# Moving weight setup into the first pass of a three-stage kernel, and folding a bias into a spare channel

## The chip, the cores and the metric

One core of one Trainium2 chip runs the whole program. Its engines work in parallel and are joined by semaphores: TensorE (PE, matmuls; its weight loads are PEld), VectorE (DVE), ScalarE (ACT), GpSimd (POOL), and SyncE (SP), which here issues every DMA. The metric is the device time of one execution in microseconds; lower is better. TensorE's granted clock is told as a share of 2.4 GHz, so 0.50 is its lower level of 1.2 GHz.

## What is computed

`x` is 8 images of 128 channels by 96 × 96 pixels, float32. The reference adds a mixer's output and then a mixture of experts:

```python
def mixer(x, W_in, b_in, dw_w, dw_b, gamma, beta, W_out, b_out):
    uv = x @ W_in.T + b_in
    u, v = jnp.split(uv, 2, axis=-1)
    u = silu(u)
    v = depthwise_conv7_along_the_sequence(v, dw_w) + dw_b
    y = u * silu(v)
    y = layernorm(y, eps=1e-5) * gamma + beta
    return y @ W_out.T + b_out

# four directions: rows, columns, and both reversed; their mean, back in image form
x = x + mean_of_4(mixer(seq(layernorm_over_channels(x))))
t = tokens(x)
n = layernorm(t)
probs = softmax(n @ router_w + router_b); top 2 of 8, normalised
t = t + sum_k top_p[k] * (n @ expert_w[k] + expert_b[k])
```

Tokens that are centred over their channels sum to zero, so the last of the 128 channels follows from the others: if the weights' last row is subtracted from all rows, that channel's place in the contraction is free and can carry a bias. The experts' stage does this in both kernels.

## The kernel before

The program has three stages that follow each other, each with one queue of instructions per engine written out by hand. There is no scheduler: the order of the calls in the loops is the order on the engine.

**`project_in`** (the first pass) runs 192 steps of 384 tokens, 24 steps an image. TensorE does in step t: the mean of chunk t (L272, fp32 against a 1/128 matrix), the variance of chunk t−1 (L280, into a row of a shared tile), the product of chunk t−42 (L300 to L307) and the spread of the roots of chunk t−40 (L289). The product gives u and v: a bias matmul of three bf16 rows (`ones_n` by `bu`, L300, for u alone; v's bias is part of the convolution's bias), and then 18 matmuls of 128 × 128 in f16, three products of high and low parts for each of three token groups and two outputs. DVE centres the tokens in place (L427), runs the chain of the roots once an image (a reciprocal over 384 columns among it, L437), multiplies with the spread root (L464), and copies u out of PSUM (L471). ACT squares, makes the high part (L356) and copies v out. POOL makes the low part (L261). SP loads the first three images in twelve transfers of 1152 KB (L200), then nine small ones that lay the bias parts into three rows (L223), then 16 pad rows of v (L225, L226), and then stores v and u of each step (L205, L208) from three output buffers each. The input weights are scaled and split on DVE in steps 1, 4 and 10.

**`mixer`** starts with a setup block of its own: SP loads seven small weights (L561 to L565), DVE and TensorE centre and scale W_out, and then TensorE lays the convolution's tap matrix `t_w` (a band matrix over positions, 48 columns of positions by 128 channels) with 48 × 4 one-row and seven-row fp32 matmuls (L673, L676), each slot copied out by ACT or DVE in turn. POOL fills `v_s` with ones there. After the block the main part runs 32 half-passes (8 images, 2 sequences, 2 halves) of 12 chunks. SP opens it by loading v and u of halves 0 and 1 chunk by chunk (L743, L775); a u load waits until ACT has made the silu of the chunk that holds its buffer. POOL copies the loaded v (L806, `v_t`) and takes powers for the roots (L813), ACT makes the silus (L908, L914) and normalises (L922), DVE does the statistics.

**`experts`** has a setup block too: four weight loads, the column load `zc` (L1111) and four row loads `zr`, then biases (L1126, L1127) into the last rows once DVE has subtracted the last row, spread by TensorE (L1147), from all; scaling and splitting on DVE. POOL fills two token buffers' last rows there (L1137, L1139). The main part runs 16 half-images of 36 tiles; POOL's sum of row and column results (L1516) opens it.

In the listing `done(...)` issues an instruction and waits until it has ended, and `At` is a position in the sequence of half-passes.

## Time and profile before

| | us |
|---|---|
| three runs | 4237.71, 4242.88, 4246.01 |
| median | 4242.88 |
| the profiled execution, device time | 4240.75 |
| its span, first to last instruction | 4238.8 |
| PE busy in it | 3252.2 (77%) |
| DVE busy | 3291.7 (78%) |
| ACT busy | 2602.0 (61%) |
| POOL busy | 2973.2 (70%) |
| mean granted clock of TensorE | 0.742 |

Busy shares are means over stages that differ. The first pass lasts until about 648 us, the mixer with its setup until 2426 us, and the experts take the rest. How to read the rows further below: a timeline has the start in us, the duration, engine, line, operation, and `out<-in`; `xN` is a run of N alike, and brackets at the end hold the idle time ahead and what ended it. A window has its length, then the busy time of each engine with its instructions in parentheses, then the granted clock, the DMA engines' mean busy share and GB/s.

### The profile page before, as it was taken

What the parts mean: (1) busy time and instruction counts of PE and PEld (TensorE: products, weight loads), DVE (VectorE), ACT (ScalarE), POOL (GpSimd) and SP (SyncE); (2) the same over time, 40 slices, a digit from 0 to 9 for tenths busy, and PEclk for the clock granted to TensorE, in tenths of its full rate; (3) what the DMA queues carried; (4) which work ended last, traced back from release to release, by engine and by line L of the source; (5) the groups of instructions that cost most, each with busy time, mean ns of one, the idle gap of its engine ahead of it and who ended that gap; (6) DMA issues with size and microseconds to landing.
All of it is one profiled execution on the core that took longest, in us unless ns stands there. A gap on an engine that the chain in (4) does not pass through costs nothing. (4 is left out here: it accounts for less than half of the span.)

```text
span 4238.8 us, 80009 instructions
## 1 busy us (share of the span) xinstructions
PE 3252.2 (77%) x22158; PEld 2134.8 (50%) x22158; DVE 3291.7 (78%) x7179; ACT 2602.0 (61%) x6579; POOL 2973.2 (70%) x3494
## 2 busy tenths in 40 slices
PE   8999988477777677777777557777878777777877
PEld 4666567366665566666666323333433333333333
DVE  4666631388888888888888758888888888888888
ACT  3555531477777777777777535556666555656665
POOL 1333320388888888888888847777877777777788
PEclk9999955555555555555555569999999999999999
DMA  4666540555555555555555232131323232223210
GB/s 180 203 204 203 152 120 16 122 149 148 148 149 146 149 148 147 151 145 150 147 148 148 95 114 102 63 109 65 113 68 111 69 111 69 104 68 111 68 38 34
DMA packets 708931, 507.20 MB, mean 120 GB/s; under 512 B 374118, under 2 KB 670503, under 8 KB 703272
## 3 DMA queue, kind: packets, MB, share of 16 engines
q1 hardware_dynamic: 708392, 501.11, 39.3%
q8 instruction: 205, 3.36, 0.3%
q14 instruction: 334, 2.74, 0.2%
HBM read 312.17 MB, written 188.77 MB: 118 GB/s over the span
## 5 line engine op out<-in xcount | busy, mean ns | idle before, releaser
L1482 ACT ACTIVATE part<-pair,gate 128x128 f32<-128x128 f32 x2304 | 655.7, 369 | 627.6 <-PE pair L1382 494.1
L864 PE MATMUL pair<-t_w,v_t 55*96 55x96 f32 x8192 | 850.7, 388 | 163.2 <-ACT sv L914 131.4
L864 PEld LDWEIGHTS pair<-t_w,v_t 55*96 55x96 f32 x8192 | 754.8, 268 | 255.5 <-ACT sv L914 160.9
L813 POOL TENSOR_TENSOR rstd<-var,mhalf 96x8 f32<-96x8 f32 x384 | 764.4, 1991 | 34.9 <-DVE var L987 19.1
L922 ACT ACTIVATE y_t<-y_t,rstd 96x128 f32<-96x128 f32 x1536 | 505.7, 405 | 344.2 <-POOL rstd L813 344.2
L1663 DVE SCALAR_TENSOR_TENSOR acc<-pair,gate,acc 128x128 f32<-128x128 f32 x1728 | 605.5, 350 | 61.9
L975 DVE TENSOR_TENSOR y_t<-sv,y_t 96x768 f32<-96x768 f32 x512 | 485.7, 966 | 171.4 <-ACT sv L914 158.0
L873 PE MATMUL bank<-ident,y_t 96*128 96x96 f32 x1536 | 350.9, 383 | 344.8 <-POOL y_t L822 327.4
L1534 POOL TENSOR_TENSOR part<-part 128x256 f32<-128x256 f32 x576 | 427.1, 742 | 197.8 <-ACT part L1482 194.4
L982 DVE BATCH_NORM_STATS2 stats<-y_t 96x6 f32<-96x256 f32 x1536 | 534.5, 406 | 0.0
L1382 PE MATMUL pair<-ew_hi,tok_hi 128*128 128x512 f16 x1152 | 460.2, 400 | 94.9 <-DVE acc L1663 83.0
L822 POOL TENSOR_TENSOR y_t<-y_t 96x512 f32<-96x512 f32 x384 | 399.1, 1039 | 182.2 <-ACT y_t L922 120.3
L261 POOL TENSOR_TENSOR h_lo<-hf_n,h_hi 128x384 f16<-128x384 f32 x192 | 180.7, 941 | 455.6 <-ACT h_hi L356 455.6
L1382 PE MATMUL pair<-ew_lo,tok_hi 128*128 128x512 f16 x1152 | 460.9, 400 | 0.0
L1382 PE MATMUL pair<-ew_hi,tok_lo 128*128 128x512 f16 x1152 | 460.1, 399 | 0.0
L873 PEld LDWEIGHTS bank<-ident,y_t 96*128 96x128 f32 x1536 | 238.5, 218 | 424.7 <-POOL y_t L822 305.5
L914 ACT ACTIVATE sv<-pair 96x768 f32<-96x768 f32 x512 | 407.5, 796 | 52.7 <-PE pair L864 52.7
L996 DVE TENSOR_TENSOR y_t<-y_t,rstd 96x512 f32<-96x512 f32 x384 | 347.9, 906 | 52.9 <-POOL rstd L813 39.0
L806 POOL COPY v_t<-v_s 119x512 f32<-119x512 f32 x384 | 259.3, 684 | 159.1 <-DMA v_s<-v_tokens 159.1
L1540 POOL TENSOR_TENSOR fin<-part,acc 128x128 f32<-128x128 f32 x576 | 271.0, 471 | 126.3 <-DVE acc L1663 65.0
L1660 DVE TENSOR_SCALAR acc<-pair,gate 128x128 f32<-128x128 f32 x576 | 198.9, 345 | 176.9 <-PE pair L1382 144.1
L1536 POOL TENSOR_TENSOR part<-part 128x128 f32<-128x128 f32 x576 | 293.4, 509 | 45.2
(248 smaller groups left out, 6684.6 us busy)
## 6 DMA issues: line engine op xcount, KB each, us to landing
v_s<-v_tokens SPq DMA_DIRECT2D x768, 96.0 KB
u_s<-u_tokens SPq DMA_DIRECT2D x384, 192.0 KB, 2.6
xc<-in_x SPq DMA_DIRECT2D x32, 1152.0 KB, 6.4
v_tokens<-o_v SPq DMA_DIRECT2D x192, 192.0 KB, 2.1
u_tokens<-o_u SPq DMA_DIRECT2D x192, 192.0 KB, 2.4
z_cols<-zt SPq DMA_DIRECT2D x192, 192.0 KB, 2.8
z_rows<-zt SPq DMA_DIRECT2D x192, 192.0 KB, 2.7
zc<-z_cols SPq DMA_DIRECT2D x8, 4608.0 KB, 14.6
```

The lines of the kernel that those rows point to most:

```text
L813: nc.gpsimd.tensor_tensor(rstd[0:LINE, n % 3, :, :], var[0:LINE, n % 3, :, :], mhalf[0:LINE, 0:1].unsqueeze(2).to_broadcast([LINE, CH, 2]) ...
L822: nc.gpsimd.tensor_tensor(y[:, :, :, 0], y[:, :, :, 0], y[:, :, :, 1], ALU.add).then_inc(s_z, 1)
L864: mm = nc.tensor.matmul(out[:, :, c, :], v_t[VR * r:VR * r + VK, k % 2, o, :, c], t_w[VR * r:VR * r + VK, o * CB + c, :].rearrange("p (m d ...
L873: mm = nc.tensor.transpose(bank[n % 4][:, j * LINE:(j + 1) * LINE], y_t[0:LINE, k % 2 * HL + n * CH + j, :, 0], ident[0:LINE, 0:LINE])
L914: nc.scalar.activation(sv[0:LINE, o % 2, :, :, :].rearrange("p m r k -> p r m k"), pair[o % 2][0:LINE, :, 0:CB * 2 * HL].rearrange("p r (m ...
L922: ins = nc.scalar.activation(y, y, ACT.Copy, scale=rstd[0:LINE, n % 3, j, 0:1])
L975: nc.vector.tensor_tensor(y, sv[0:LINE, o % 2, :, :, :].rearrange("p m r (c d) -> p m (r c) d", d=2), u, ALU.mult).then_inc(s_y, 1)
L982: ins = nc.vector.bn_stats(stats[0:LINE, n % 2, j, :], y_t[0:LINE, k % 2 * HL + n * CH + j, :, :].rearrange("p c d -> p (c d)"))
L1382: mm = nc.tensor.matmul(o, a[:, p, ts], b[:, es, :].rearrange("p e c -> p (e c)"), start=(k == 0), stop=(k == 2))
L1482: last = nc.scalar.activation(part[:, s % PR, e, :], pair[1][:, s % 2, e * C:(e + 1) * C], ACT.Copy, scale=gate[:, p, s, 4 + e:5 + e])
L1534: nc.gpsimd.tensor_tensor(p[:, 0:2, :], p[:, 0:2, :], p[:, 2:4, :], ALU.add).then_inc(s_pl, 1)
L1663: last = nc.vector.scalar_tensor_tensor(out=a, in0=pair[0][:, t % 2, e * C:(e + 1) * C], scalar=gate[:, p, t, e:e + 1], in1=a, op0=ALU.mul ...
```

## The change

Five things are done together.

1. **Bias of u in the spare channel.** The rows 96 to 127 of `h_hi` are filled once with the scale, and only channels 0 to 126 are written afterwards; `h_lo` has zero there. From every input weight the last column is subtracted, and the last column becomes u's bias. The bias matmul, its nine transfers and its split on DVE are gone. Its place on TensorE in the steady step:

Before, TensorE in a steady step; `pair` is a PSUM tile, `h_hi` the high part of the normalised tokens:

```order
L272 MATMUL bank<-xc,mean_w 128x384 [waits x_centred]
L280 MATMUL bank<-sq_n,var_sel 96x384 [waits x_squared]
L300 MATMUL pair<-bu,ones_n 128x384 [waits v_copied,u_copied,h_low_done]
L305 MATMUL pair<-win_hi,h_hi 128x128
L307 MATMUL pair<-win_hi,h_hi 128x128
```

After, TensorE at the same place:

```order
L335 MATMUL bank<-xc,mean_w 128x384 [waits x_centred]
L343 MATMUL bank<-sq_n,var_sel 96x384 [waits x_squared]
L365 MATMUL pair<-win_hi,h_hi 128x128 [waits v_copied,u_copied,h_low_done]
L367 MATMUL pair<-win_hi,h_hi 128x128
L365 MATMUL pair<-win_lo,h_hi 128x128
```

The waits of L300 now stand at the first product matmul, and nothing is between it and the variance matmul.

2. **All weight setup in the first pass.** The experts' and the mixer's weights are loaded behind the twelve image loads, and their small matmuls and DVE steps are hung into steps 9 to 34 of the first pass. The experts' first matmuls come behind step 10:

After, TensorE at steps 10 and 11 (`t_raw` holds the expert weights for now; `rw_last` is the router's last row):

```order
L335 MATMUL bank<-xc,mean_w 128x384 [waits x_centred]
L343 MATMUL bank<-sq_n,var_sel 96x384 [waits x_squared]
L388 MATMUL pair<-t_raw,ones_f 128x512 [waits expert_weights_loaded]
L388 MATMUL pair<-t_raw,ones_f 128x512
L389 MATMUL pair<-rw_last,ones_f 128x8
L335 MATMUL bank<-xc,mean_w 128x384 [waits x_centred]
```

Before, no matmul stood between the variance of one step and the mean of the next there. The new wait is for four loads that SP issues behind the image loads.

3. **Tap matrix by transfers.** The 192 + 192 tap matmul passes and 48 copies are gone. DVE lays the taps as seven rows; POOL clears `t_raw`; 96 transfers of 7 × 128 and two of 1 × 96 × 64 lay them shifted by a row each; POOL copies the result into `t_w` in eight pieces at its steps 30 to 37.

Before, SP from the first image loads to the pad rows (`pad_v` are v's pad rows):

```order
L200 DMA xc<-in_x 128x2304 x11
L223 DMA bu<-bu_part 1x16x8 [waits input_weights_dve_step]
L223 DMA bu<-bu_part 1x16x8 x8
L225 DMA v_tokens<-pad_v 3x128
```

After, SP behind the pad rows until the first stores:

```order
L277 DMA t_raw<-taps 7x128 [waits tap_rows_cleared,input_weights_dve_step]
L277 DMA t_raw<-taps 7x128 x47
L279 DMA t_raw<-cb_row 1x96x64
L277 DMA t_raw<-taps 7x128 x48
L279 DMA t_raw<-cb_row 1x96x64
L241 DMA v_tokens<-o_v 128x3x128 [waits v_copied]
L244 DMA u_tokens<-o_u 128x3x128 [waits u_copied]
```

The nine bias transfers went; eleven weight loads, two bias-row loads and these 98 transfers came in, all ahead of the first store. The 98 wait for POOL's fill and for DVE's step 23.

4. **The mixer's opening.** Its block of setup is gone; SP waits only for POOL's fill of `v_s`. SP loads half 0 chunk by chunk, then all of v of half 1, then the first of half 2, and then all of u of half 1. ACT makes the silu of u of half 1 in the first four steps of the first half-pass, three in each.

Before, SP in the loads of half 1 (`v_s`, `u_s` are the load buffers):

```order
L743 DMA v_s<-v_tokens 6x8x64
L775 DMA u_s<-u_tokens 96x512 [waits silu_u_done]
L743 DMA v_s<-v_tokens 48x8x64 [waits v_chunk_laid_out]
L743 DMA v_s<-v_tokens 6x8x64
L743 DMA v_s<-v_tokens 48x8x64
L743 DMA v_s<-v_tokens 6x8x64
L775 DMA u_s<-u_tokens 96x512 [waits silu_u_done]
```

After, SP at the end of those loads:

```order
L834 DMA v_s<-v_tokens 48x8x64 [waits v_chunk_laid_out]
L834 DMA v_s<-v_tokens 6x8x64
L834 DMA v_s<-v_tokens 48x8x64
L834 DMA v_s<-v_tokens 6x8x64
L840 DMA v_s<-v_tokens 48x8x64 [waits v_chunk_laid_out]
...
L847 DMA v_s<-v_tokens 3x64
L866 DMA u_s<-u_tokens 96x512 [waits silu_u_done] x12
```

No v load of half 1 stands behind a u load of half 1 any more.

5. **The experts' opening.** The setup block is gone; SP's first transfer is the column load, then row groups and x pieces in turn. POOL's two constant fills stand behind its first twelve sums, and ACT and DVE wait for them before the first token pieces.

The diff, cut to its core:

```diff
-                sp.dma_start(bu_row[:, :], b_uv[0:1, :]).then_inc(s_w, 16)
+                sp.dma_start(bu_col[:, :], b_uv[0, :].rearrange("(c a) -> c a", a=1)).then_inc(s_w, 16)
...
-                sp.wait_ge(s_wd, BU_STEPS)
-                for k in range(3):
-                    for j in range(TJ):
-                        sp.dma_start(bu3[k:k + 1, j, :], bu_part[:, k, :]).then_inc(s_b3, 16)
...
+                sp.dma_start(ew.rearrange("p (e c) -> p e c", e=E), g["expert_w"].rearrange("e d c -> d e c")).then_inc(s_ex, 16)
+                sp.dma_start(ew_last.rearrange("p (e c) -> p e c", e=E),
+                             g["expert_w"][:, C - 1:C, :].rearrange("e d c -> d e c")).then_inc(s_ex, 16)
...
+                sp.wait_ge(s_wd, EX_SHIFTED)
+                sp.dma_start(ew[C - 1:C, :], g["expert_b"].rearrange("(a e) c -> a (e c)", a=1)).then_inc(s_eb, 16)
+                sp.dma_start(rw[C - 1:C, :], g["router_b"].rearrange("(a e) -> a e", a=1)).then_inc(s_eb, 16)
+                sp.wait_ge(s_wd, PAD_STEPS)
...
+                sp.wait_ge(s_wd, MX_TAPS)
+                sp.wait_ge(s_tz, 1)
+                for r in range(2):
+                    for m in range(HL):
+                        sp.dma_start(t_raw[VR * r + m:VR * r + m + TAPS, 2 * m:2 * m + 2, :], taps[:, r, :, :]).then_inc(s_td, 16)
+                    row = VR * r + VW
+                    sp.dma_start(t_raw[row:row + 1, :, :], cb_row[:, r:r + 1, :].to_broadcast([1, 2 * HL, C // 2])
+                                 ).then_inc(s_td, 16)
                 for t in range(G):
...
-                done(nc.gpsimd.memset(ones3[:, :], 1.0))
+                done(nc.gpsimd.memset(h_hi[96:128, :, :], H_SCALE))
+                done(nc.gpsimd.memset(h_lo[96:128, :, :], 0.0))
...
+                pool.wait_ge(s_wd, EX_DONE)
+                nc.gpsimd.memset(raw, 0.0).then_inc(s_tz, 1)
                 for t in range(G):
                     pool.wait_ge(s_hh, t + 1)
-                    nc.gpsimd.tensor_tensor(h_lo[:, t % HR, :], hf[:, t % NHF, :], h_hi[:, t % HR, :], ALU.subtract
-                                            ).then_inc(s_hl, 1)
+                    nc.gpsimd.tensor_tensor(h_lo[0:C - 1, t % HR, :], hf[0:C - 1, t % NHF, :], h_hi[0:C - 1, t % HR, :],
+                                            ALU.subtract).then_inc(s_hl, 1)
+                    if TAP_STEP <= t < TAP_STEP + 8:
+                        if t == TAP_STEP:
+                            pool.wait_ge(s_td, 16 * 2 * (HL + 1))
+                        ns = slice(8 * (t - TAP_STEP), 8 * (t - TAP_STEP) + 8)
+                        nc.gpsimd.tensor_copy(t_w[:, ns, :], t_raw[:, :, ns].rearrange("p m n -> p n m")).then_inc(s_tw, 1)
+                pool.wait_ge(s_tw, 8)
 
...
-                        pe.wait_ge(s_b3, 16 * 3 * TJ)
-                        pe.wait_ge(s_wd, IN_STEPS)
-                    nc.tensor.matmul(u_bank[:, 0:TB], ones3[:, :], bu3[:, :, :].rearrange("p j c -> p (j c)"),
-                                     start=True, stop=False, skip_group_check=True)
+                        pe.wait_ge(s_wd, SETUP_STEPS)
...
+                    if t == 10:
+                        ex_last_rows()
+                    if t == 16:
+                        ex_largest()
+                    if t == 18:
+                        ex_factors()
+                    if t == 22:
+                        mx_natural()
+                    if t == 25:
+                        mx_bias()
+                    if t == 27:
+                        mx_mean()
+                    if t == 30:
+                        mx_largest()
+                    if t == 33:
+                        mx_factors()
...
+                    if t == LAG:
+                        pe.wait_ge(s_wd, SETUP_STEPS)
...
+                    done(nc.vector.tensor_copy(last_col[:, :, :], win_n[:, :, C - 1:C]))
+                    for k in range(2):
+                        done(nc.vector.tensor_scalar(win_n[:, k, :], win_n[:, k, :], last_col[:, k, :], None, ALU.subtract))
+                    done(nc.vector.tensor_copy(win_n[:, 0, C - 1:C], bu_col[:, :]))
...
+                def ex_shift():
+                    dve.wait_ge(s_ex, 16 * 4)
+                    dve.wait_ge(s_wp, 3)
+                    for n in range(2):
+                        half = ew[:, n * 4 * C:(n + 1) * 4 * C]
+                        done(nc.vector.tensor_tensor(half, half, area[n], ALU.subtract))
+                    done(nc.vector.tensor_tensor(rw[:, :], rw[:, :], u_bank[:, 0:E], ALU.subtract))
+                    assert step[0] == EX_SHIFTED
...
-                    if t == 10:
+                    if t == 9:
                         split()
+                    if t == 11:
+                        ex_shift()
+                    if t == 14:
+                        ex_max_rows()
+                    if t == 17:
+                        ex_factor_row()
+                    if t == 19:
+                        ex_split()
+                    if t == 21:
+                        mx_rows()
+                    if t == 23:
+                        mx_taps()
+                    if t == 26:
+                        mx_gamma()
+                    if t == 28:
+                        mx_centred()
+                    if t == 31:
+                        mx_factor_row()
+                    if t == 34:
+                        mx_split()
...
-                for hh in range(2):
-                    for n in range(HCH):
-                        load_v(hh, n)
-                        load_u(hh, n)
+                sp.wait_ge(s_one, 1)
+                for n in range(HCH):
+                    load_v(0, n)
+                    load_u(0, n)
+                for n in range(HCH):
+                    load_v(1, n)
                 load_v(2, 0)
+                for n in range(HCH):
...
+                        if s < ZOUT and first:
+                            for n in range(3 * s, 3 * s + 3):
+                                u_out(At(0, 1), 1, n)
...
-                for n in range(HCH):
-                    u_out(At(0, 1), 1, n)
...
-                for b in range(2):
-                    for p in range(XG):
-                        load_x(b, p)
+                load_zc(sp, 0)
+                for k in range(ZG):
+                    load_zr(sp, 0, k)
+                    if k < XG:
+                        load_x(0, k)
+                for p in range(XG):
...
+                    if s - ZS == KC:
+                        constants()
```

## Rows read from the trace of the kernel before

**Rows 1.** Windows by stage: busy PE, PEld, DVE, ACT, POOL; clock, DMA share, GB/s.

```profile
76.26:507.00 430.74, 422.25 (x3558) 265.70 (x3557) 274.39 (x518) 235.13 (x452) 141.53 (x149) 1.00 0.63 190
507.00:648.19 141.19, 115.50 (x884) 83.42 (x883) 53.96 (x100) 49.03 (x90) 39.20 (x44) 0.57 0.42 126
648.19:750.34 102.15, 87.41 (x402) 84.96 (x402) 15.88 (x57) 9.21 (x24) 3.69 (x10) 0.50 0.01 1
750.34:840.00 89.66, 28.20 (x298) 27.12 (x300) 26.24 (x45) 35.86 (x59) 28.35 (x35) 0.61 0.66 134
...
2426.28:2461.55 35.27, 6.97 (x18) 3.66 (x18) 10.71 (x26) 0.00 (x0) 16.29 (x12) 0.50 0.55 216
```

**Rows 2.** Timeline of TensorE, one steady step: start us, duration us.

```profile
302.22 0.81 PE L272 MATMUL bank<-xc,mean_w 128*128 128x384 f32 x2
302.86 0.81 PE L280 MATMUL bank<-sq_n,var_sel 128*96 128x384 f32 x2
303.60 0.33 PE L300 MATMUL pair<-bu,ones_n 3*128 3x384 bf16 x1
303.87 0.23 PE L305 MATMUL pair<-win_hi,h_hi 128*128 128x128 f16 x1
```

**Rows 3.** Line 437, the reciprocal of an image's roots.

```profile
L437 DVE RECIPROCAL vr_n<-vr_n x8: 2541/2542/2543, 55.2 to 523.2; 96x384 f32<-96x384 f32 x8
```

**Rows 4.** Timeline of TensorE at the first pass's end.

```profile
641.80 0.47 PE L300 MATMUL pair<-bu,ones_n 3*128 3x384 bf16 x1 [0.76 <-DVE o_u L471]
642.21 0.29 PE L305 MATMUL pair<-win_hi,h_hi 128*128 128x128 f16 x1
```

**Rows 5.** The line of u's copy on DVE, 640 to 645 us.

```profile
L471 DVE TENSOR_SCALAR o_u<-pair,scales x2: 616/616/617, 641.1 to 644.3; 128x384 f32<-128x384 f32 x2
```

**Rows 6.** Timeline of SP, from 645 us.

```profile
648.19 0.35 SPq L561 DMA_DIRECT2D y_t<-in_L_conv_W_out  x1
```

**Rows 7.** Timeline of SP, from 749 us.

```profile
750.35 1.82 SPq L743 DMA_DIRECT2D v_s<-v_tokens  x4
```

**Rows 8.** Timeline of POOL in the mixer's opening.

```profile
809.77 0.61 POOL L806 COPY v_t<-v_s 119x512 f32<-119x512 f32 x1 [20.07 <-DMA v_s<-v_tokens]
...
827.13 1.65 POOL L813 TENSOR_TENSOR rstd<-var,mhalf 96x8 f32<-96x8 f32 x1
```

**Rows 9.** Timeline of POOL around the experts' start.

```profile
2427.09 7.77 POOL L1137 MEMSET tok_hi<- 32x9216 f16 x1
...
2461.56 15.68 POOL L1516 TENSOR_TENSOR zr<-zr,zc 128x384 f32<-128x384 f32 x12 [18.86 <-POOLq L1113]
```

**Rows 10.** Line 1111, the column load: issue to landing.

```profile
DMA to landing us min/median/max: 14.4/14.4/14.4
```

**Rows 11.** Timeline of DVE, first use of the first half-image's roots.

```profile
2498.08 0.20 DVE L1589 TENSOR_TENSOR vv<-vv 128x36 f32<-128x36 f32 x1 [0.41 <-ACT vv L1452]
```

**Rows 12.** One window behind the first image loads, columns of Rows 1.

```profile
36.00:40.00 4.00, 4.00 (x13) 1.83 (x12) 1.64 (x4) 1.57 (x3) 0.00 (x0) 1.00 0.21 66
```

**Rows 13.** Timeline of DVE, input weights' split at step 10.

```profile
26.62 0.15 DVE L407 COPY scales<-pair 128x3 f32<-128x3 f32 x1
...
29.64 0.42 DVE L421 TENSOR_TENSOR win_lo<-wf,win_hi 128x256 f16<-128x256 f32 x1
```

**Rows 14.** Timeline of TensorE in the experts' setup.

```profile
2430.91 3.78 PE L1147 MATMUL pair<-x,ones_row 1*128 1x512 f32 x4 [7.99 <-DMA rw_last<-in_L_ffn_router_w]
```

**Rows 15.** Windows, DVE alone: the sum over ten setup stretches.

```profile
sum 20.30, DVE 17.52; mean DVE 1.75
```

**Rows 16.** Line 300, whole span: duration ns min/median/max, first and last start.

```profile
L300 PE MATMUL pair<-bu,ones_n x192: 318/332/474, 77.6 to 641.8; 3*128 3x384 bf16 x192
```

**Rows 17.** Line 223, nine small transfers between on-chip buffers: issue and landing.

```profile
L223 SPq DMA_DIRECT2D bu<-bu_part x9: 576/589/642, 28.9 to 34.0; - x9
...
DMA to landing us min/median/max: 5.0/6.7/8.5
```

**Rows 18.** Line 225, pad rows to HBM: issue on SP.

```profile
L225 SPq DMA_DIRECT2D v_tokens<-pad_v x8: 272/272/457, 34.7 to 39.2; - x8
```

More of the change, by code:

```diff
@@ L184, in project_in @@
         s_out = [sem(f"uv_stored_{k}") for k in range(OR)]
+        raw = t_raw[:, :, :].rearrange("p m n -> p (m n)")
+        ew = raw[:, 0:E * C]
+        ew_neg = raw[:, E * C:2 * E * C]
+        ew_last = raw[0:1, 2 * E * C:3 * E * C]
+        area = [pair[k][:, 0, :] for k in range(2)]
         G = B * NTB
@@ L306, in product @@
                                              stop=(n == 2), skip_group_check=True)
-                            mm = nc.tensor.matmul(u_bank[:, j * C:(j + 1) * C], tok, ww[:, 1, :], start=False, stop=(n == 2),
+                            mm = nc.tensor.matmul(u_bank[:, j * C:(j + 1) * C], tok, ww[:, 1, :], start=(j == 0 and n == 0), stop=(n == 2),
                                                   skip_group_check=True)
@@ L323, in factors, with ex_last_rows, ex_largest @@
                     nc.tensor.matmul(v_bank[:, 0:3], ones_f[:, :], srow[:, :], start=True, stop=True).then_inc(s_wp, 1)
+                def ex_last_rows():
+                    pe.wait_ge(s_ex, 16 * 4)
+                    for n in range(2):
+                        nc.tensor.matmul(area[n], ones_f[:, :], ew_last[:, n * 4 * C:(n + 1) * 4 * C], start=True, stop=True)
+                    nc.tensor.matmul(u_bank[:, 0:E], ones_f[:, :], rw_last[:, :], start=True, stop=True).then_inc(s_wp, 1)
+                def ex_largest():
+                    pe.wait_ge(s_wd, EX_NATURAL)
+                    for n in range(4):
+                        mm = nc.tensor.matmul(area[0][0:1, n * C:(n + 1) * C], ex_max[:, n:n + 1], ident[:, :], start=(n == 0),
+                                              stop=True, skip_group_check=True)
+                    mm.then_inc(s_wp, 1)
@@ new lines, in mx_largest, with mx_factors @@
+                def mx_largest():
+                    pe.wait_ge(s_wd, MX_CENTRED)
+                    for n in range(2):
+                        mm = nc.tensor.matmul(area[1][0:1, n * C:(n + 1) * C], wo_max[:, n:n + 1], ident[:, :], start=(n == 0),
+                                              stop=True, skip_group_check=True)
+                    mm.then_inc(s_wp, 1)
+                def mx_factors():
+                    pe.wait_ge(s_wd, MX_FACTORS)
+                    nc.tensor.matmul(area[0][:, 0:2], ones_f[:, :], wo_row[:, :], start=True, stop=True).then_inc(s_wp, 1)
@@ new lines, in ex_factor_row @@
+                def ex_factor_row():
+                    dve.wait_ge(s_wp, 4)
+                    done(nc.vector.tensor_reduce(ex_q[:, 0:1], area[0][0:1, 0:2 * C], AX.X, ALU.max))
+                    done(nc.vector.tensor_reduce(ex_q[:, 1:2], area[0][0:1, 2 * C:4 * C], AX.X, ALU.max))
+                    done(nc.vector.tensor_scalar(ex_q[:, 0:2], ex_q[:, 0:2], TINY, None, ALU.add))
+                    done(nc.vector.reciprocal(ex_q[:, 2:4], ex_q[:, 0:2]))
+                    for n in range(2):
+                        done(nc.vector.tensor_scalar(ex_row[:, 2 * n:2 * n + 1], ex_q[:, 2 + n:3 + n], T_TOP, None, ALU.mult))
+                        done(nc.vector.tensor_scalar(ex_row[:, 2 * n + 1:2 * n + 2], ex_q[:, n:n + 1], 1.0 / (T_TOP * H_SCALE),
+                                                     None, ALU.mult))
+                    assert step[0] == EX_FACTORS
@@ new lines, in mx_factor_row @@
+                def mx_factor_row():
+                    dve.wait_ge(s_wp, 9)
+                    done(nc.vector.tensor_reduce(wo_q[:, 0:1], area[1][0:1, 0:2 * C], AX.X, ALU.max))
+                    done(nc.vector.tensor_scalar(wo_q[:, 0:1], wo_q[:, 0:1], TINY, None, ALU.add))
+                    done(nc.vector.reciprocal(wo_q[:, 1:2], wo_q[:, 0:1]))
+                    done(nc.vector.tensor_scalar(wo_row[:, 0:1], wo_q[:, 1:2], T_TOP, None, ALU.mult))
+                    done(nc.vector.tensor_scalar(wo_row[:, 1:2], wo_q[:, 0:1], 1.0 / (T_TOP * Z_SCALE), None, ALU.mult))
+                    assert step[0] == MX_FACTORS
@@ L839, in half_of @@
                         power(at, s)
+                nc.gpsimd.memset(v_s[:, :, :, :], 1.0).then_inc(s_one, 1)
                 for k in range(2):
@@ L1507, in _, with constants @@
             def _(pool):
+                def constants():
+                    nc.gpsimd.memset(rs[:, :, :], 0.0).then_inc(s_pc, 1)
+                    for e in range(E):
+                        nc.gpsimd.memset(order[:, e:e + 1], float(E - e)).then_inc(s_pc, 1)
+                    pool.wait_ge(s_pc, 1 + E)
+                    nc.gpsimd.memset(tok_hi[96:128, :, :], H_SCALE).then_inc(s_pc, 1)
+                    pool.wait_ge(s_pc, 2 + E)
+                    nc.gpsimd.memset(tok_lo[96:128, :, :], 0.0).then_inc(s_pc, 1)
+                    pool.wait_ge(s_pc, 3 + E)
                 def z_sum(at, h, n):
```

437 lines of the change are left out of this document (153 added, 284 removed).

## The prediction

> **What bounds the kernel now.** I read the windows by stage first, then the timeline inside each stage that the change touches. They show four different limits. In the first pass's long middle (76.26 to 507 us) TensorE is busy 422.25 of 430.74 us at full clock: it is the bound, and what leaves its queue there comes off the time. At that pass's end, 507 to 648 us, the clock is mostly at its lower level (mean 0.57) and TensorE is idle 26 of 141 us. Between 648.19 and 750.34 us lies the mixer's weight setup: DMA share 0.01, DVE busy 16 of 102 us, TensorE 87 at half clock. Nothing of the images moves there, so all of it is path. The same holds for the 35.27 us of the experts' setup, and the mixer's opening (89.66 us, no engine busy over 36) is a chain of waits [rows 1]. The two later main loops (840 to 2426, and from 2461 us on) are not touched.
>
> **Bias matmul, steady steps.** The variance matmul starts 0.64 us behind the mean matmul (both fp32, two passes), the bias matmul 0.74 behind the variance matmul, and the first product matmul 0.27 behind the bias matmul [rows 2]. So the bias matmul costs 0.27 us and a gap of 0.10. I take both, 0.37 us per step. If the gap belongs to the change from fp32 to 16-bit data it only moves to the product; and if moreover the 0.27 shrinks to the bare columns (384 at 2.4 GHz), 0.16 us is the low end. The stretch holds 150 products, those of steps 42 to 191, at 430.74/150 = 2.87 us each; 150 × 0.37 = 55.5 us (low end 150 × 0.16 = 24). Does DVE take over? It is busy 274.39 us there, 1.83 a step [rows 1], against a new step of 2.5. But one 2.54 us reciprocal per image [rows 3] holds up the centring behind it, and a faster TensorE runs into that sooner; I give back 0.7 us for each of 6 images, 4 us. Term: **+51**.
>
> **Bias matmul, the pass's end.** A mean clock of 0.57 over 141 us is some 20 us at full and 120 at half [rows 1]. A step at half clock takes 3.3 us [rows 5], so 36 of the 42 last steps are slow. There the bias matmul waits for DVE's copy of u, and the product starts 0.41 us behind it [rows 4]; with the bias matmul gone the wait stands before the product, and the loop from copy to copy is 0.41 us shorter. 36 × 0.40 + 6 × 0.26 = **+16** (columns alone: 36 × 0.32 + 6 × 0.16 = 12.5).
>
> **Mixer's setup.** From the first weight load at 648.19 to the first v load at 750.35 are 102.2 us [rows 6, 7]. Now SP waits there only for POOL's fill of `v_s`, one of POOL's ten instructions of 3.69 us together [rows 1]; with its semaphore some 2 us. Term: **+100** (98 to 100.5).
>
> **Mixer's opening.** POOL waited 20.07 us for `v_s` of half 1, since SP stood at a u load that waits for ACT, with v chunks queued behind it; eight v copies ran from 809.77 on, and the first rstd, behind them on POOL, started at 827.13 [rows 8]. Now the twelve v chunks of half 1 go first. A chunk costs SP four transfers, 1.82 us [rows 7], so the eight late ones are issued within 15 us of the wait's start at 789.7, the last by some 804.5, landed near 807, and POOL can reach rstd near 809: 18 us sooner. Against it, ACT's twelve u copies of half 1 move into the first half-pass, three in each of four steps, and the u loads are now what is queued last. I take **+13**, between 5 and 18.
>
> **Experts' setup.** The first z sum starts at 2461.56 [rows 9]. Now the column load is the stage's first transfer: issued at 2426.3, landed 14.4 us later [rows 10], and the first row group some 1.5 behind it: 2442.2. Term: **+19.5** (17 to 21). POOL's token constants, two fills of 7.77 us that hid under the load, now stand behind the twelve sums of 15.68 us: done by 2442 + 15.7 + 16.2 = 2474. The roots of the half-image, behind which the token pieces are wanted, came at 2498.08 [rows 11], 36.5 us behind the first sum, so 2478.7 now. Hidden with 4 us to spare; when the cover is gone it costs what it overshoots.
>
> **What the first pass pays.** *Expert row.* The matmuls of the last expert row, behind step 10, wait for four loads that SP issues behind all twelve image loads. The DMA share is down to 0.21 in the window from 36 to 40 us [rows 12], so they land near 40. Step 10 was reached at 26.6 [rows 13]. Its matmuls took 3.78 us at half clock [rows 14], which a TensorE that has stood still for 13 us may well show again. Step 11 so begins near 44, where it began at 26.7: −17.4. *Old split.* It ran from 26.62 to 30.06 [rows 13] and lost its bias half: +2.6. *DVE.* The ten new blocks were busy 17.5 us where they stood before [rows 15], some 20 with the gaps between them. I take 9 as lying in the slack of steps, 11 as holding the pass. *TensorE.* The experts' eighteen small matmuls took 6.97 us at half clock [rows 1], 3.78 of them told; with the mixer's alike, 6 us at half and 3 at full clock. *Clock and the four added instructions ahead of the weights:* 1. Sum: −17.4 + 2.6 − 11 − 3 − 1 = **−30**, between −18 (blocks all hidden) and −45 (all paid, and the clock low for longer).
>
> *SP.* Here a new wait could take the old one's place. The tap rows are ready when DVE is through step 23, near 75 us on the shifted scale. Then 98 transfers between on-chip buffers stand ahead of every store. The first product, at 77.6 before [rows 16], comes near 109; three output buffers carry it to some 113.3. So SP may take (113.3 − 75)/98 = 0.39 us for each. Two rows are near: the nine transfers between on-chip buffers, 0.59 us of issue and (34.0 − 28.9)/8 = 0.64 apart [rows 17], moved in pieces of 8 bf16; the pad rows, 3 × 128, 0.27 us of issue [rows 18]. A tap transfer is 7 × 128 fp32, in shape near to the pad rows: I take 0.31 to 0.36 us, done by 105 to 110. Cost 0; at 0.63 they end at 136.7 and cost 23.
>
> A landing of 5.0 to 8.5 us is what the nine show, but their issues stood 0.64 us apart, so they overlapped [rows 17]. The Trainium skill, *DMA: Bandwidth & Descriptors*, "Rules for kernel authors", speaks against this part of the change: many small transfers should be coalesced, since under 64 KB one pays mostly overhead. [...]
>
> *POOL.* The fill of 128 × 6144 and eight tap copies go into POOL's idle time (busy 141.53 of 430.74 us in the steady stretch [rows 1]); the copies have two steps of lead. Cost 0 to 5, taken as 0.
>
> **Sum.** 51 + 16 + 100 + 13 + 19.5 − 30 = 169.5. The profiled execution took 4240.75 us, 2 us below the median of the runs shown, 4242.88. 4240.75 − 169.5 = 4071.3, against the median 4073.4; I predict **4072**.
>
> **Rivals.**
> *A, SP pays 0.63 us a transfer*, as for the nine: the stores wait 23 us, 4095. For: the same kind of buffers at both ends. Against: pieces of 16 bytes there, rows of 512 here. 8%.
> *B, only the columns are saved:* steady 24 − 2, end 12.5, so 32.5 less gain, 4104. For: nothing shows to which side the gap of 0.10 belongs. Against: 0.27 from bias to product [rows 2]. 7%. The Trainium skill, *TensorE: Matmul & The Clock Gate*, "Wait — 56ns, not 53.3ns?", spaces back-to-back matmuls by N/2.4 GHz + 2.5 ns, 0.163 us for 384 columns; the trace has 0.27 and does not agree.
> *C, the first pass pays double*, −60 for −30: all blocks paid, and the clock at its lower level until the products begin. 4102. 7%.
> *D, the clock holds in the pass's end:* steps of 2.35 us instead of the 2.87 that a slow one takes then, 36 × 0.9 = 33 us more, 4038. Against: less work for TensorE, not more. 4%.
> *E, slower: the transfers go one at a time.* Were each paid to its landing before the next can be issued, they last 98 × 6.7 = 657 us by the nine's median [rows 17], from 75 to 732, and hold all stores, so TensorE stops at its third product: 619 us of stand against 170 of gain, near 4690. It turns slower than before from (113.3 + 170 − 75)/98 = 2.1 us a transfer. Against: the issue spacings above. 2%.
>
> **Chances and range.** Forecast 72%, A 8, B 7, C 7, D 4, E 2. The unknown costs around the forecast (first pass −18 to −45, opening 5 to 18, experts 17 to 21, bias terms) give 4045 to 4095; 4110 takes in B and C; D, E and the forecast's tails stay out. Range 4045 to 4110. About 0.2% (8 us) is what a measurement of this kernel can tell from no change: faster 0.97, same 0.01, slower 0.02.
>
> **What would show it.** In the new windows and timelines: a steady step of 2.5 us with variance to product 0.64 to 0.74 apart; step 11 of the first pass near 44 us, first product near 109; the 98 issues 0.31 to 0.36 us apart and ended before the fourth product; no stretch with a DMA share of 0.01 behind the pass, and the first v load within 3 us of its end; rstd of the opening 18 us sooner on its stage's scale; the first z sum 16 us behind the mixer's end. I am wrong if the issues are over 0.39 us apart, if a steady step is over 2.65 us, or if the fills of the token buffers are waited for.

## The result, and the profile after the change

The changed kernel takes 4074.48 us (median, 4073.54 to 4077.08); the kernel before, timed beside it, 4240.94 us (4237.71 to 4246.01). The ratio is 0.9607, with a 95% interval of 0.9591 to 0.9624. 4072 was predicted. The time lies in the stated range and within 3 us of the forecast, but that it comes so close is luck: two steps of the prediction missed by over 30 us each, in opposite directions.

Windows of the changed kernel. Each ends at an event: the first product, the last variance matmul, the last copy of u, the first v load, the first `y_t<-sv` of the second half, the mixer's last transform on POOL, the first z sum, the end. Columns: length, then busy us (instructions) of PE, PEld, DVE, ACT and POOL, PE clock, DMA share, GB/s.

```profile
0.00:110.70 110.70, 77.74 (x219) 36.69 (x220) 52.99 (x136) 25.73 (x47) 11.17 (x19) 0.88 0.35 137
110.70:529.40 418.70, 373.16 (x3449) 266.77 (x3447) 275.43 (x521) 234.56 (x456) 154.53 (x158) 0.96 0.68 198
529.40:614.70 85.30, 57.56 (x798) 45.75 (x796) 51.45 (x96) 45.94 (x85) 37.40 (x41) 0.98 0.68 192
614.70:620.36 5.66, 0.00 (x0) 0.00 (x0) 0.60 (x1) 1.85 (x2) 1.81 (x1) 0.64 0.42 120
620.36:693.55 73.19, 28.06 (x298) 26.97 (x298) 25.99 (x45) 33.60 (x58) 28.29 (x35) 0.64 0.66 154
693.55:2276.39 1582.84, 1137.16 (x9428) 965.38 (x9428) 1407.97 (x2772) 1188.53 (x2757) 1367.04 (x1118) 0.50 0.52 143
2276.39:2296.90 20.51, 1.19 (x6) 0.63 (x4) 0.00 (x0) 1.38 (x4) 1.03 (x1) 0.50 0.79 317
2296.90:4071.70 1774.80, 1386.13 (x7392) 673.92 (x7392) 1468.55 (x3584) 1059.79 (x3152) 1397.02 (x2123) 0.93 0.24 83
```

The kernel before, cut at the same events, gives the ledger. The spans are 4238.8 and 4071.7 us.

| stretch | before | after | gain | predicted |
|---|---|---|---|---|
| start to the first product | 77.65 | 110.70 | −33.1 | −30 |
| to the last variance matmul | 433.85 | 418.70 | +15.2 | +51 |
| to the last copy of u | 132.85 | 85.30 | +47.6 | +16 |
| to the first v load (setup block) | 106.00 | 5.66 | +100.3 | +100 |
| mixer's opening | 89.51 | 73.19 | +16.3 | +13 |
| mixer, main part | 1581.06 | 1582.84 | −1.8 | 0 |
| to the first z sum | 40.64 | 20.51 | +20.1 | +19.5 |
| experts, main part | 1777.24 | 1774.80 | +2.4 | 0 |
| sum | | | +167.0 | +169.5 |

The second and third rows are the two misses.

**The stand at the fifth product.** A stand is a stretch in which TensorE only waits. SP's queue in the changed kernel (start, duration, `xN` issues in a run):

```profile
77.30 36.19 SPq L277 DMA_DIRECT2D t_raw<-taps  x48
113.53 0.58 SPq L279 DMA_DIRECT2D t_raw<-cb_row  x1
114.16 35.12 SPq L277 DMA_DIRECT2D t_raw<-taps  x48
149.32 0.55 SPq L279 DMA_DIRECT2D t_raw<-cb_row  x1
149.92 0.58 SPq L241 DMA_DIRECT2D v_tokens<-o_v  x1
```

48 issues took 36.19 us, 0.75 each, and the 98 ended at 149.9 instead of 105 to 110. The line of DVE's copy of u shows who paid (idle time ahead of it, then who waited for it), and the timelines of DVE and TensorE show where:

```profile
  DMA u_tokens<-o_u: 48.1, 9
...
  PE pair L365: 39.0, 7
```

```profile
153.69 0.62 DVE L689 TENSOR_SCALAR o_u<-pair,scales 128x384 f32<-128x384 f32 x1 [35.33 <-DMA u_tokens<-o_u]
...
154.41 0.27 PE L365 MATMUL pair<-win_hi,h_hi 128*128 128x128 f16 x1 [33.72 <-DVE o_u L689]
```

DVE waited 48.1 us in nine places for output buffers, TensorE 39.0 us in seven for DVE. 33.7 of these are one piece: the first four products run (110.7 to 119.1 us), DVE's fourth copy finds no free output buffer, and the fifth product waits for that copy. The store that frees the buffer is issued at 149.92, and DVE copies at 153.69.

**The clock at the pass's end.** TensorE's windows behind the last reciprocal, in the kernel before (clock is the column behind the instructions):

```profile
520.00:530.00 10.00, 5.82 (x61) 0.88 0.47 139
600.00:640.00 40.00, 34.69 (x250) 0.50 0.41 124
```

And in the changed kernel, where the last reciprocal starts at 539.8:

```profile
540.00:545.00 5.00, 1.79 (x28) 0.96 0.42 119
545.00:550.00 5.00, 3.96 (x43) 0.69 0.42 120
550.00:560.00 10.00, 6.93 (x102) 1.00 0.73 206
```

Before the change the clock fell to its lower level behind the last reciprocal and stayed there to the end of the pass. Here it falls too (0.69 in the mean from 545 to 550), but is back at 2.4 GHz from 550 on. A step then takes 1.95 us, where it took 3.3 [rows 5].

**The steady step** is as predicted. TensorE in the changed kernel, at the place of [rows 2]:

```profile
302.54 0.81 PE L343 MATMUL bank<-sq_n,var_sel 128*96 128x384 f32 x2
303.18 0.22 PE L365 MATMUL pair<-win_hi,h_hi 128*128 128x128 f16 x1
...
304.35 0.81 PE L335 MATMUL bank<-xc,mean_w 128*128 128x384 f32 x2
```

The product starts 0.64 us behind the variance matmul, where it was 0.74 + 0.27 with the bias matmul between them. 0.37 us are gone, and the mean matmuls of 301.89 and 304.35 are 2.46 apart, where they were 2.83.

**The start.** TensorE behind step 10, to be set beside [rows 13, 14]:

```profile
25.99 0.89 PE L343 MATMUL bank<-sq_n,var_sel 128*96 128x384 f32 x2
41.17 3.77 PE L388 MATMUL pair<-t_raw,ones_f 1*128 1x512 f32 x4 [14.30 <-DMA rw_last<-in_L_ffn_router_w]
44.75 0.43 PE L389 MATMUL pair<-rw_last,ones_f 1*128 1x8 f32 x2
45.11 1.65 PE L335 MATMUL bank<-xc,mean_w 128*128 128x384 f32 x2
```

TensorE stood 14.30 us for the weights, its row of matmuls took the same 3.77 us as in the old setup, and step 11 began at 45.11 (44 was predicted).

**Openings.** POOL's lines at the places of [rows 8, 9]:

```profile
674.79 3.26 POOL L908 TENSOR_TENSOR rstd<-var,mhalf 96x8 f32<-96x8 f32 x2 [6.90 <-DVE var L1084]
...
2296.90 16.01 POOL L1511 TENSOR_TENSOR zr<-zr,zc 128x384 f32<-128x384 f32 x12 [19.48 <-DMA zr<-z_rows]
```

The first rstd starts 54.4 us behind the first v load (before: 76.8) and waits for DVE now, not behind v copies. The first z sum starts 20.5 us behind the mixer's end.

### The profile page after: what moved, and what is told of

The parts are those of the page before. It is cut to its first block and busy times, and to the rows that moved or that the text cites. A ratio compares the mean times of both kernels' runs of the same rounds, so it can differ in the third digit from the quotient of the medians.

```text
span 4071.7 us, 79074 instructions
## 1 busy us (share of the span) xinstructions
PE 3061.0 (75%) x21582; PEld 2016.1 (50%) x21582; DVE 3283.0 (81%) x7151; ACT 2591.4 (64%) x6555; POOL 2998.3 (74%) x3494
## 5 line engine op out<-in xcount | busy, mean ns | idle before, releaser
L318 POOL TENSOR_TENSOR h_lo<-hf_n,h_hi 127x384 f16<-127x384 f32 x192 | 181.1, 943 | 347.0 <-ACT h_hi L480 346.6
L1093 DVE TENSOR_TENSOR y_t<-y_t,rstd 96x512 f32<-96x512 f32 x384 | 347.2, 904 | 33.2 <-POOL rstd L908 19.5
L901 POOL COPY v_t<-v_s 119x512 f32<-119x512 f32 x384 | 259.9, 686 | 31.6 <-DMA v_s<-v_tokens 31.6
```

## The experiments

Each run stands beside runs of the kernel before on the same chip, whose medians were 4239.4 to 4241.8 us; its ratio and interval are to these. The changed kernel takes 4074.5. Differences of one or two us between variants are within what the executions of one variant scatter.

### What the bias matmul costs, and what holds the clock down

Two runs ask the same from both sides. The first puts the matmul back into the changed kernel:

```diff
+                    nc.tensor.matmul(u_bank[:, 0:TB], ones3[:, :], bu3[:, :, :].rearrange("p j c -> p (j c)"),
+                                     start=True, stop=False, skip_group_check=True)
                     for j in range(TJ):
...
```

> The changed kernel with a bias matmul of the old form (3 rows of bf16, 384 columns, zeros) put back ahead of each product, everything else as changed. Theory: it costs 0.37 us in each steady step (150 x 0.37 - 4 = 51 us), and at the pass's end it keeps the clock at its lower level after the stand at the last reciprocal, as before the change, some 48 us: 4074 + 99 = 4173. Rival: the clock recovered for another reason than the missing bias matmul (another phase of the pass, the setup elsewhere), then 4074 + 51 + 16 = 4141 with the clock at 1.00 from some 5 us behind the reciprocal on.

Measured: 4168.61 us (ratio to before 0.9832, interval 0.9815 to 0.9848). TensorE's windows behind the last reciprocal:

```profile
590.00:600.00 10.00, 6.22 (x59) 0.75 0.42 118
600.00:640.00 40.00, 34.59 (x245) 0.50 0.42 119
```

The clock stays at 0.50 to the end of the pass at 710 us, and the time is 94 us up, against 99 by the theory and 67 by its rival. 48.5 us of it lie between the first product and the last variance matmul, 46.9 behind it.

The second takes the matmul out of the kernel before, so that u is left without its bias:

```diff
-                    nc.tensor.matmul(u_bank[:, 0:TB], ones3[:, :], bu3[:, :, :].rearrange("p j c -> p (j c)"),
-                                     start=True, stop=False, skip_group_check=True)
                     for j in range(TJ):
...
```

> The kernel before with only the bias matmul taken out (u's bias is left out of the computation; its nine transfers and split stay). Theory: 51 us in steady steps and 48 at the pass's end, where the clock recovers: 4241 - 99 = 4142. Rival: the clock stays low at the pass's end, 16 us there: 4241 - 67 = 4174.

Measured: 4140.28 us (0.9769, 0.9753 to 0.9786). From the first product (76.6 us) to the last variance matmul (458.7) it takes 382.1 us for 433.9: 51.8 less, as the sum had it. From there to the last copy of u (543.9) it is 85.2 for 132.9: 47.7. Its windows there:

```profile
470.00:480.00 10.00, 5.58 (x60) 0.83 0.45 134
480.00:540.00 60.00, 41.44 (x589) 1.00 0.68 202
```

So the whole third row of the ledger is the bias matmul's: 16 us by the prediction's sum for the matmul alone, the rest through the clock. The second row is +51.8 of the bias and, by difference, −36.6 of the stand. (The stand itself is 33.7 us; behind it the clock is 0.55 from 150 to 160 us, which may be the rest.)

Why the clock comes back is a question of its own. Two more runs vary what stands in its way. One puts the bias matmul back, but gives the zeros 128 rows instead of 3. Its lines differ from the run with the matmul put back in this:

```diff
-        ones3 = sb("ones3_n", [3, 128], BF16)
-        bu3 = sb("bu3", [3, TJ, C], BF16)
+        ones3 = sb("ones3_n", [128, 128], BF16)
+        bu3 = sb("bu3", [128, TJ, C], BF16)
```

> As the run with the bias matmul put back, but the zeros are added by a matmul of 128 rows instead of 3, at the same place and with the same 384 columns. Theory 1 (place): the clock stays low at the pass's end since the matmul stands in the loop between DVE's u copy and the product, which at the lower clock makes a step 3.27 us; rows don't matter: 4169 as with 3 rows. Theory 2 (kind of work): it stays low since a 3-row matmul is too little work in that time; then it recovers with 128 rows, steps of 2.2 us: 4169 - 36 = 4133.

Measured: 4102.88 us (0.9677, 0.9661 to 0.9694), less than either theory gave. Its windows behind the last reciprocal, and its steady step:

```profile
560.00:570.00 10.00, 5.87 (x61) 0.74 0.41 118
570.00:580.00 10.00, 7.61 (x96) 0.91 0.58 164
580.00:590.00 10.00, 7.01 (x96) 1.00 0.67 191
```

```profile
302.43 0.81 PE L347 MATMUL bank<-sq_n,var_sel 128*96 128x384 f32 x2
303.07 0.33 PE L366 MATMUL pair<-bu,ones_n 128*128 128x384 bf16 x1
303.23 0.22 PE L371 MATMUL pair<-win_hi,h_hi 128*128 128x128 f16 x1
```

With 128 rows the matmul starts 0.64 us behind the variance matmul and the product 0.16 behind it. With three rows, in the first run of this section, the same lines are

```profile
302.73 0.81 PE L347 MATMUL bank<-sq_n,var_sel 128*96 128x384 f32 x2
303.47 0.33 PE L366 MATMUL pair<-bu,ones_n 3*128 3x384 bf16 x1
303.73 0.23 PE L371 MATMUL pair<-win_hi,h_hi 128*128 128x128 f16 x1
```

The spacings are 0.74 and 0.26. So a matmul of 384 columns costs 0.16 us when its rows are those of its neighbours, and 0.36 to 0.37 when they are three between 128s. The prediction left open whether the gap belongs to the change from fp32 to 16-bit data; with 128 rows that change is there too, and the spacing is the 0.64 of two fp32 matmuls, so it costs nothing. By the Trainium skill, *TensorE: Matmul & The Clock Gate*, "Wait — 56ns, not 53.3ns?", back-to-back matmuls start N/2.4 GHz + 2.5 ns apart, 0.163 us here: the trace agrees for 128 rows, and not for three. The clock came back too, after some 7 us at the lower level. So of theory 2 the clock held, and its price for the steady step was too high: some 22 us of the 28 above the changed kernel lie ahead of the last variance matmul, 7 behind it.

The other leaves three rows, but moves the matmul ahead of the wait for DVE's copy. Beside the changed kernel it has

```diff
                     pe.wait_ge(s_hl, t + 1)
+                    nc.tensor.matmul(mean_bank[(t + 1) % 2][:, 0:TB], ones3[:, :], bu3[:, :, :].rearrange("p j c -> p (j c)"),
+                                     start=True, stop=True, skip_group_check=True)
```

> The changed kernel with a 3-row matmul of 384 columns again in each step, of zeros, but into a bank of the means and ahead of the wait for DVE's u copy, so that it runs while TensorE would wait. Theory 1 (place): 0.3 to 0.4 us in each steady step, 45 to 55 us, and at the pass's end nothing, the clock recovers: 4074 + 50 = 4124. Theory 2 (kind of work): the clock stays low behind the last reciprocal with steps of some 2.9 us for 1.95, 36 us more: 4160.

Measured: 4128.87 us (0.9736, 0.9720 to 0.9752), near theory 1's 4124. Its windows behind the last reciprocal:

```profile
590.00:600.00 10.00, 7.14 (x58) 0.63 0.41 118
600.00:610.00 10.00, 9.08 (x81) 0.69 0.56 159
610.00:640.00 30.00, 23.36 (x298) 1.00 0.67 189
```

The clock comes back here as well, though later, at 606 us, 12 us behind the wait. Neither theory stands alone: in these runs it takes the three rows and the place in the loop together to hold the clock down. What tells the cases apart for the chip is left open. It is not that TensorE waits for DVE in each slow step. That wait is 0.44 us where the clock stays down:

```profile
540.43 0.47 PE L300 MATMUL pair<-bu,ones_n 3*128 3x384 bf16 x1 [0.44 <-DVE o_u L471]
```

and the same 0.44 in the changed kernel just before the clock comes back:

```profile
546.48 0.26 PE L365 MATMUL pair<-win_hi,h_hi 128*128 128x128 f16 x1 [0.44 <-DVE o_u L689]
```

Nor is it chance in one execution: the four executions of each of these variants lie within 4 to 9 us of each other, and a clock that comes back or not is worth some 30.

### What the 98 transfers cost

> The changed kernel with the taps first written to HBM once and the 96 transfers of 7 x 128 reading from there instead of from the on-chip buffer; same shapes, same place in SP's queue. Theory (kind of buffer): issues between on-chip buffers cost 0.57 to 0.75 us, those with HBM at one end 0.3 to 0.4, so the 98 take 30 to 40 us, end near 117 to 120, and the stand shrinks from 34 to about 4: 4045. Rival (shape): it is the seven rows, each with its own piece, that make an issue 0.69 us: time 4076 to 4080 with the stand unchanged or 2 to 3 us longer.

```diff
+                sp.dma_start(taps_d[:, :, :, :], taps[:, :, :, :]).then_inc(s_tt, 16)
+                sp.wait_ge(s_tt, 16)
...
-                        sp.dma_start(t_raw[VR * r + m:VR * r + m + TAPS, 2 * m:2 * m + 2, :], taps[:, r, :, :]).then_inc(s_td, 16)
+                        sp.dma_start(t_raw[VR * r + m:VR * r + m + TAPS, 2 * m:2 * m + 2, :], taps_d[:, r, :, :]).then_inc(s_td, 16)
```

Measured: 4036.82 us (0.9521, 0.9506 to 0.9537), 37.7 below the changed kernel and 8 below the 4045 of the theory. SP's queue:

```profile
76.55 0.27 SPq L277 DMA_DIRECT2D taps_d<-taps  x1
77.81 16.80 SPq L281 DMA_DIRECT2D t_raw<-taps_d  x48
94.65 0.62 SPq L283 DMA_DIRECT2D t_raw<-cb_row  x1
...
112.27 0.60 SPq L243 DMA_DIRECT2D v_tokens<-o_v  x1
```

The same shape, read from HBM, is issued every 0.35 us; from the on-chip buffer every 0.75. It is the kind of buffer that is read, not the seven rows. The stand is gone with it: TensorE waits 5.7 us in all for DVE's copy (39.0 in the changed kernel). From the first product (110.3) to the last variance matmul (493.4) it takes 383.1 us for 418.7, so the stand cost 35.6 by this run, beside the 36.6 by difference above.

Another way to be rid of the stand is to leave the transfers as they are and issue them between the stores:

> The changed kernel, with its 98 tap transfers issued two behind each pair of stores instead of all ahead of the first store, and POOL's tap copies at its steps 60 to 67. Theory: in the changed kernel TensorE stood 33.7 us at its fourth product since SP was busy with 98 issues of 0.74 us; SP has 1.6 us of room in a step of 2.46, so the stand goes and nothing takes its place: 4074 - 35 = 4039 (4034 to 4045). Rival: the stand only hid another limit (the mixer's weights, or tap copies on POOL in steps that have the root chain), and part comes back: 4050 to 4074.

```diff
                 for t in range(G):
                     store(t)
+                    for j in range(2 * t, min(2 * t + 2, 2 * (HL + 1))):
+                        tap_transfer(j)
...
-TAP_STEP = 30
+TAP_STEP = 60
```

Measured: 4055.02 us (0.9562, 0.9546 to 0.9578): 19.5 us gained of 35. (The expectation puts the stand at the fourth product; it is at the fifth.) SP's queue:

```profile
119.82 0.45 SPq L241 DMA_DIRECT2D v_tokens<-o_v  x1
120.31 0.48 SPq L244 DMA_DIRECT2D u_tokens<-o_u  x1
120.83 1.47 SPq L278 DMA_DIRECT2D t_raw<-taps  x2
122.35 0.44 SPq L241 DMA_DIRECT2D v_tokens<-o_v  x1
```

Two stores and two transfers fill 2.53 us of SP, more than TensorE's step of 2.46. Image loads and long issues come on top: the 96 tap transfers are issued from 115.7 to 253.8 us, 2.88 us a step. So SP is the bound for these 49 steps, and DVE still waits 31.7 us for output buffers. I had counted 1.6 us of room against 1.5 of issues, which is no room. The rival, that part comes back, holds, with another place than the two it named.

### The weights' place, the mixer's opening, and all together

```diff
                 for p in range(1, XP):
                     load(0, p)
-                for i in range(1, XB):
-                    for p in range(XP):
-                        load(i, p)
                 sp.dma_start(ew.rearrange("p (e c) -> p e c", e=E), g["expert_w"].rearrange("e d c -> d e c")).then_inc(s_ex, 16)
...
+                load(1, 0)
+                load(1, 1)
                 sp.wait_ge(s_wd, EX_SHIFTED)
...
+                load(1, 2)
+                load(1, 3)
+                for p in range(XP):
+                    load(2, p)
                 sp.wait_ge(s_wd, PAD_STEPS)
```

> The changed kernel with the experts' and the mixer's eleven weight loads issued behind image 0's four loads instead of behind all twelve; two loads of image 1 follow, then the two bias rows, then the other six image loads. Theory: TensorE's 14.3 us wait behind step 10 goes, with it the slow clock of the steps behind it (3 us), and everything of the pass comes that much sooner, the 98 transfers too, so their stand of 34 us stays as it is: 4074 - 17 = 4057. Rival: the image loads or the bias rows are then late for a later step, and the wait only moves: 4068 to 4074.

Measured: 4057.83 us (0.9570, 0.9556 to 0.9585), where 4057 was expected. The first product comes at 94.7 us instead of 110.7, and the row matmuls run at once and at the higher clock:

```profile
27.12 1.98 PE L391 MATMUL pair<-t_raw,ones_f 1*128 1x512 f32 x4
```

So of the 33.1 us by which the first product comes later than before the change, 16.0 are the weights' place in SP's queue. The other 17.1 are what is left by difference, the steps of the setup themselves by the prediction's sum; no run took them apart.

> The changed kernel with the mixer's opening in its old order, SP's loads of half 1 (v and u in turn) and ACT's twelve u copies ahead of the first half-pass. Theory: the 16 us that the opening is shorter come from this reorder: 4074 + 16 = 4090. Rival: they come from the fewer waits around the stage's start (the setup's end, the clock), then 4074 to 4078.

```diff
-                for n in range(HCH):
-                    load_v(0, n)
-                    load_u(0, n)
-                for n in range(HCH):
-                    load_v(1, n)
-                load_v(2, 0)
-                for n in range(HCH):
-                    load_u(1, n)
+                for hh in range(2):
+                    for n in range(HCH):
+                        load_v(hh, n)
+                        load_u(hh, n)
+                load_v(2, 0)
```

Measured: 4084.20 us (0.9632, 0.9617 to 0.9647). POOL's wait for v in its opening (us in all, times, longest):

```profile
POOL v_t L898 <- DMA v_s<-v_tokens: 56.5, 24, 20.3
```

The 20.3 us wait is back, but it costs 9.7 us, not 16. The rest of the opening's 16.3 us is there in the old order too: from the first v load to the first rstd it takes 71.8 us, for 76.8 in the kernel before, with the loads issued at the same spacing and landing sooner (a u load in 3.7 us at the median for 4.8). Why they land sooner wasn't tried.

ACT's side, changed back in the run above and alone in the next:

```diff
-                        if s < ZOUT and first:
-                            for n in range(3 * s, 3 * s + 3):
-                                u_out(At(0, 1), 1, n)
...
+                for n in range(HCH):
+                    u_out(At(0, 1), 1, n)
                 half_of(0, 0, 2)
```

> The changed kernel with SP's new order (all v of half 1 ahead of its u) but ACT's twelve u copies of half 1 back ahead of the first half-pass. Theory: SP's order alone frees POOL by 18 us, but ACT then stands at u loads that now come last (until some 687 in the profile of the changed kernel, where it starts to normalise at 676.5), so 10 of the 16 us are lost: 4084. Rival: ACT's place is immaterial, POOL's wait was all: 4074 to 4077.

Measured: 4074.25 us (0.9603, 0.9589 to 0.9618), the changed kernel's time. The rival holds: SP's order is all of the 9.7 us, and where ACT copies u makes no difference.

Last, the two edits that paid, and the transfers spread:

```diff
                 for t in range(G):
                     store(t)
+                    if t < 2 * (HL + 1):
+                        tap_transfer(t)
...
-TAP_STEP = 30
+TAP_STEP = 104
```

> All that the runs so far suggest together: weight loads as in the run with early weights, taps read from HBM, one tap transfer behind each of the first 98 pairs of stores, POOL's tap copies at its steps 104 to 111. Theory: 4037 of the run with taps from HBM, less 17 for the early weights, less 3 to 7 for what is left of the stand (the taps would otherwise end right where the first stores want to go): 4015 (4010 to 4022). Rival: the tap copies on POOL or the transfers between stores bring waits of their own in the steady steps, as with two on-chip transfers a step: 4022 to 4037.

Measured: 4021.55 us (0.9488, 0.9475 to 0.9501), 53 us better than the changed kernel, at the upper end of the theory's 4010 to 4022. Beside the run with taps from HBM alone it is 15.3 us better. The first product comes 17.5 us sooner (92.8 for 110.3), from the early weights. From there to the last variance matmul it takes 383.8 us for 383.1, so spreading the transfers brought nothing: reading from HBM had left only 5.7 us of TensorE's wait, and 6.3 are there still.

## Why the prediction was right and wrong

- **The bias matmul in steady steps** (+51): right, 51.8 by the run without it. The 0.37 us is not columns and a change of type, but 0.16 of columns and 0.21 for three rows between 128s. Rival B fell; the gap belongs to the 3-row matmul and went with it.
- **The pass's end** (+16): wrong, +47.6. The step that failed is "so 36 of the 42 last steps are slow", carried over to the changed kernel: there the steps are not at half clock any more, and take 1.95 us. Rival D, with 4%, was the case. That its price of 33 us agrees with the 31.6 that were missed comes from a slip: by its own steps, 36 × (2.87 − 2.35) is 19 us and the time 4053; 33 belongs to steps of 1.95. The argument against D was that TensorE has less work, not more. The runs show that less work does not settle it: the clock comes back with the matmul gone, and also with the same 384 columns in each step, if they have 128 rows or stand ahead of the wait.
- **SP's transfers** (cost 0): wrong, 36.6 us. The mis-sized term is the issue, 0.31 to 0.36 us for a measured 0.75. The choice was made by shape, "near to the pad rows", against the nine that shared the kind of buffers; it was the buffers that counted. Rival A had the mechanism, and with 0.63 us too small a price: 23 us for 36.6. The prediction's own sign of being wrong, issues over 0.39 us apart, has come up, though the time agrees. Two smaller sizes of the same sum were off too, in opposite directions. The first products and output buffers carry TensorE to 120.7 us, 10.0 behind the first product, where 4.3 were counted. And the store that ends the stand has to land, 3.8 us from its issue to DVE's copy, which was put at nothing.
- **Not serialised** (rival E): right to be held small: the transfers overlap, and the issue is all that SP pays. The Trainium skill's rule to coalesce small transfers (*DMA: Bandwidth & Descriptors*, "Rules for kernel authors") was a better guide than my choice as to the sign: they cost something. The price was on SP's queue: 72.6 us for the 98 issues (77.3 to 149.9), and about half of that with HBM at one end, where next to nothing of it held up the stores.
- **The mixer's setup** (+100) and **the experts'** (+19.5): right, 100.3 and 20.1. POOL's constants stayed hidden: they are through at 2329.1 us, and POOL then waits 9.4 us for ACT.
- **The mixer's opening** (+13): the mechanism right, its size 9.7 us. The first rstd came 17.4 us sooner than in the old order (54.4 us behind the first v load for 71.8), and nearly half of that was lost again behind it. Of the other 6.6 us of the measured 16.3 no cause is shown.
- **The first pass** (−30): −33.1, with 16.0 of it from the weights' place; step 11 at 45.1 for 44, first product at 110.7 for 109.

The two misses, +31.6 and −36.6, cancel to 5 us. With the stand and a clock that stays low the time would have been 4106; with the clock and no stand 4038, which is outside the range of 4045 to 4110. The forecast's path had 72%, and what happened was rivals A and D at once, a case for which the prediction has no sum.

## What to carry to other kernels

Price an issue by what the queue pays for that kind of buffers, not by its shape, and check the queue's total against the step: 98 cheap-looking transfers ahead of a store cost 36.6 us, and that cost vanished when the source was in HBM. Look for a 3-row matmul between full ones, above all in a loop with another engine: it costs 0.37 us for 0.16, and here another 32 us through the clock. Where work is moved into an early stage, load its operands ahead of the bulk transfers that don't need to be first: 16 us here, for a change in the order of issues only.

## What the runs showed of the hardware that I had not expected

- A 384-column bf16 matmul between 128-row matmuls took 0.16 us with 128 rows and 0.37 us with three.
- At the pass's end the clock fell to its lower level in every variant, at a wait of TensorE for DVE of 2.3 to 3.2 us. Without the bias matmul it was back after some 3 us (changed kernel) to 10 us (the run with ACT's copies ahead of the first half-pass, still at 0.51 from 552 to 555 us), with 128 rows after 7, with three rows off the loop after some 13. With three rows in the loop it did not come back in over 110 us, to the end of the pass, though TensorE was busy 34.59 of 40 us there.
- The same 7 × 128 transfer was issued every 0.75 us from an on-chip buffer and every 0.35 us from HBM, into the same destination.
